# Sixteen small heads through a DRAM scratch: copies by parts and halves, values by fours

### What does this kernel compute?

```python
q = (x @ W_q.T).reshape(B, L, 16, 8); k = ...; v = ...      # L = 256
q = _apply_rope(q, sin, cos); k = _apply_rope(k, sin, cos)
scores  = jnp.einsum('blhd,bshd->bhls', q, k) / math.sqrt(8)
weights = jax.nn.softmax(scores, axis=-1)
out     = jnp.einsum('bhls,bshd->blhd', weights, v).reshape(B, L, 128)
return out @ W_o.T
```

### What does the change do?

The features of q and k are ordered by feature and then head instead of by head and then feature (the weights and rope tables are laid out so ahead of the launch). Each of the six parts is written to the scratch by one DMA as soon as it is made, in three copies; when all six have landed, the stack is read back by four DMAs over 72 rows each, for q and k of heads 0 to 7 first and then of heads 8 to 15, with one semaphore for each half. All sixteen maxima come ahead of the exponentials, the first group's rows being formed and sent between them, by one DMA in place of three. The values of four heads, not two, are multiplied in one step, and the weights of half of the heads go to `qk_cos`. The turns of all engines are another table.

```diff
-C_BESIDE = 12
+C_PARTS = [(2, 0, 0), (2, 1, 0), (4, 0, 1), (5, 0, 2), (4, 1, 1), (5, 1, 2)]
...
-    steps = [("max", n) for n in range(CGROUP)] + [("rows", 0)] + [("max", n) for n in range(CGROUP, C_BESIDE)]
+    steps = [("max", n) for n in range(CGROUP)] + [("neg", 0), ("max", CGROUP), ("max", CGROUP + 1), ("rows", 0)]
+    steps += [("max", n) for n in range(CGROUP + 2, CHEADS)] + [("neg", 1)]
     for k in range(CHEADS):
         steps.append(("weights", k))
-        if C_BESIDE + k < CHEADS:
-            steps.append(("max", C_BESIDE + k))
-        if C_BESIDE + k == CHEADS - 1:
+        if k == 2:
             steps.append(("rows", 1))
-        if k >= 3 and k % 2:
-            steps.append(("values", k // 2 - 1))
-    return steps + [("values", CPAIRS - 1)]
+        if k >= 5 and k % 4 == 1:
+            steps.append(("values", k // 4 - 1))
+    return steps + [("values", CQUADS - 1)]
...
-    bounce = [nc.dram_tensor(f"bounce_{L}", (2, 3, CDH, CHEADS, T), BF16, kind="Internal").ap() for L in range(LANES)]
+    bounce = [nc.dram_tensor(f"bounce_{L}", (2, 3, 3, CDH * CHEADS, T), BF16, kind="Internal").ap() for L in range(LANES)]
...
+        if at % 8 < 4:
+            return qk_cos[L][:, at % 4, :]
         return (probsT if at % 4 < 2 else probs)[L][:, at % 2, :]
...
-                for done, w in ((s_ksplit, 1), (s_qsplit, 0)):
-                    sp.wait_ge(done[L], 5 * i + 5)
-                    for m in range(3):
-                        sp.dma_start(bounce[L][w, m].rearrange("d h n -> h d n"), parts[L][:, w, m, :]).then_inc(
-                            s_bounced[w][L], 16)
-                for w in (1, 0):
-                    sp.wait_ge(s_bounced[w][L], 48 * i + 48)
-                    for m in range(3):
-                        rows = slice(CROWS + 3 * CDH * m, CROWS + 3 * CDH * (m + 1))
-                        src = bounce[L][w].rearrange("m d h n -> (m d) (h n)") if w else bounce[L][w, m].rearrange(
-                            "d h n -> d (h n)").unsqueeze(0).broadcast_to([3, CDH, CHEADS * T])
-                        sp.dma_start(stacks[L][rows, w].rearrange("p h n -> p (h n)"), src).then_inc(s_stack[L], 16)
+                if n < len(C_PARTS):
+                    done, w, m = C_PARTS[n]
+                    sp.wait_ge((s_qsplit, s_ksplit)[w][L], 5 * i + done)
+                    rows = bounce[L][w, m] if w == 0 else bounce[L][w, :, m]
+                    sp.dma_start(rows.rearrange("r p n -> p r n"), parts[L][:, w, m, :].unsqueeze(1).broadcast_to(
+                        [P, 3, T])).then_inc(s_bounced[L], 16)
+                    return
+                if n == len(C_PARTS):
+                    sp.wait_ge(s_bounced[L], 16 * len(C_PARTS) * (i + 1))
+                g = n - len(C_PARTS)
+                heads = slice(CGROUP * g, CGROUP * (g + 1))
+                for w in range(2):
+                    sp.dma_start(stacks[L][CROWS:CSTACK, w, heads, :], bounce[L][w].rearrange(
+                        "a b (d h) n -> (a b d) h n", h=CHEADS)[:, heads, :]).then_inc(s_stack[g][L], 16)
...
-                for m in range(3):
-                    sp.dma_start(stacks[L][m:m + 1, 0, CGROUP * n:CGROUP * (n + 1), :],
-                                 neg_rows[L][2 * CGROUP * m:2 * CGROUP * (m + 1), n, :]).then_inc(s_rows[n][L], 16)
+                sp.dma_start(stacks[L][0:CROWS, 0, CGROUP * n:CGROUP * (n + 1), :], neg_rows[L][:, n, :]).then_inc(
+                    s_rows[n][L], 16)
...
-                if n == 0:
-                    pe.wait_ge(s_stack[L], 16 * STACK_DMAS * (i + 1))
+                if n % CGROUP == 0:
+                    g = n // CGROUP
+                    pe.wait_ge(s_stack[g][L], 16 * STACK_DMAS[g] * (i + 1))
...
-                for at in (2 * n, 2 * n + 1):
+                four = range(4 * n, 4 * n + 4)
+                for at in four:
                     pe.wait_ge(*is_taken(L, i, f"CT{at}"))
```

More of the change, by code:

```diff
@@ L25 @@
 CPAIRS = CHEADS // 2
+CQUADS = CHEADS // 4
 CROWS = 3
@@ L92, in core_c @@
     def core_c():
+        turn = 2
         for part, n in c_steps():
@@ L95, in core_c @@
                 uses.append((f"CS{n}", n % 2))
[L96 to L99, removed]
+            elif part == "rows" and n == 0:
+                uses.append((f"CN{n}", 2))
+            elif part in ("rows", "weights"):
+                uses.append((f"CN{n}" if part == "rows" else f"CT{n}", turn))
+                turn = (turn + 1) % 3
         uses.append(("C.O", 3))
@@ L170 @@
 BEFORE_C = (out_phases("B1") + geglu_phases(1) + [("x_of_B",)] + norm_phases(4)
-            + [("C.qk",), ("C.v",), ("C.split",), ("C.stack",)])
+            + [("C.qk",), ("C.v",), ("C.split",)] + [("C.stack", n) for n in range(len(C_PARTS) + CGROUPS)])
 AFTER_C = [("C.tok",), ("C.norm",), ("C.out",)] + norm_phases(5) + [("D.h",)] + [("D.quant", 0, k) for k in range(4)]
@@ L256 @@
     "sync": {
-        "start": "1 1 2 2 2 1 3 1 3 1 1 1 5 1 4 1 1 2 9 2 8 5 1 1 1 1 1 2 1 1 8 1 3 1 1 2 4 3 5 1 3 1 1 1 1 1",
-        "loop": "69 67 4 26 9 2 68 76 7 1 40 14 1 12",
+        "start": "2 1 6 2 1 1 1 3 2 1 1 5 7 2 1 1 4 2 9 2 2 1 1 1 2 1 1 1 1 1 1 1 2 1 1 4 10 1 3 1 2 1 9",
+        "loop": "60 6 2 2 4 10 13 18 44 60 3 2 2 1 11 4 16 85 48 15",
         "end": (
[4 rows of a table removed]
[4 rows of a table added]
         ),
@@ L266 @@
     "tensor": {
-        "start": "0 2 2 2 4 1 5 2 2 2 1 1 2 6 2 2 1 1 2 3 5 1 2 2 1 1 2 3 1 2 4 1 11 1 13 1 9",
+        "start": "0 1 1 2 1 1 1 8 1 1 1 2 4 1 1 3 1 2 2 1 1 1 3 1 1 1 5 2 2 1 4 1 2 1 1 1 4 1 4 1 10 1 19",
         "loop": (
[4 rows of a table removed]
[5 rows of a table added]
         ),
         "end": (
[4 rows of a table removed]
[4 rows of a table added]
         ),
@@ L281 @@
     "scalar": {
-        "start": "0 1 3 2 1 1 1 1 1 1 2 2 4 1 1 2 1 2 1 1 2 1 3 1 1 2 1 1 2 3 2 1 1 1 2 3 1 2 4 2 6 1 7 1 15 1 7",
+        "start": "0 2 1 1 2 5 1 1 2 3 1 3 4 1 3 2 1 2 1 4 4 2 4 1 5 2 8 2 2 1 7 1 19 1 4",
         "loop": (
[4 rows of a table removed]
[4 rows of a table added]
         ),
         "end": (
[4 rows of a table removed]
[4 rows of a table added]
         ),
@@ L296 @@
     "vector": {
-        "start": "0 2 1 1 5 1 4 2 1 3 2 2 4 1 2 1 1 1 1 1 2 6 1 1 2 1 1 1 1 1 2 3 1 2 2 1 6 1 1 1 28 1 1",
+        "start": "0 2 1 1 3 6 1 2 1 2 2 6 3 2 1 1 2 1 3 1 5 1 1 1 2 1 1 1 4 1 3 1 1 1 6 1 2 1 25 1 2",
         "loop": (
[4 rows of a table removed]
[4 rows of a table added]
         ),
         "end": (
[4 rows of a table removed]
[4 rows of a table added]
         ),
@@ L311 @@
     "gpsimd": {
[L312 to L315, removed]
+        "start": "3 3 4 1 1 1 1 4 1 1 1 1 1 1 2 5 1 2 1 1 2 1 3 1 1 2 1 1 1 1 2 1 8 3 2 1 5 1 4 1 17 1 7",
         "loop": (
-            "10 12 1 6 1 5 2 2 1 2 1 1 9 6 3 2 3 5 3 1 3 5 2 8 1 2 70 7 1 3 2 6 4 22 16 21 2 1 20 5 1 25 2 8 13 "
-            "33 4 3 11 3 4 1 5 2 1 1 2"
+            "10 11 1 1 1 2 2 4 5 4 9 5 3 5 1 2 22 17 3 6 2 1 52 4 1 2 4 3 4 3 2 75 35 1 6 2 3 34 10 2 10 8 6 1 1 "
+            "2 1 3 4 1 1 2 2 2 2"
         ),
         "end": (
[3 rows of a table removed]
[3 rows of a table added]
         ),
@@ L486, in build @@
     s_ksplit = lane_sem("s_ksplit")
-    s_bounced = [lane_sem(f"s_bounced{w}") for w in range(2)]
-    s_stack = lane_sem("s_stack")
+    s_bounced = lane_sem("s_bounced")
+    s_stack = [lane_sem(f"s_stack{g}") for g in range(CGROUPS)]
     s_neg = lane_sem("s_neg")
@@ L531, in build @@
     FIRST_PAIR = {"A": 0, "B0": PAIRS, "B1": 2 * PAIRS}
-    STACK_DMAS = 7
+    STACK_DMAS = [3, 2]
     N_PAIRS = 3 * PAIRS
@@ L654, in phase_step @@
                 sp.wait_ge(s_ksplit[L], 5 * i + 1)
-                sp.dma_start(k_heads[L][0:CROWS].rearrange("p a n -> p (a n)"), a["c_rows"]).then_inc(s_stack[L], 16)
-                for done, w in ((s_ksplit, 1), (s_qsplit, 0)):
-                    sp.wait_ge(done[L], 5 * i + 5)
-                    for m in range(3):
-                        sp.dma_start(bounce[L][w, m].rearrange("d h n -> h d n"), parts[L][:, w, m, :]).then_inc(
-                            s_bounced[w][L], 16)
-                for w in (1, 0):
-                    sp.wait_ge(s_bounced[w][L], 48 * i + 48)
-                    for m in range(3):
-                        rows = slice(CROWS + 3 * CDH * m, CROWS + 3 * CDH * (m + 1))
-                        src = bounce[L][w].rearrange("m d h n -> (m d) (h n)") if w else bounce[L][w, m].rearrange(
-                            "d h n -> d (h n)").unsqueeze(0).broadcast_to([3, CDH, CHEADS * T])
-                        sp.dma_start(stacks[L][rows, w].rearrange("p h n -> p (h n)"), src).then_inc(s_stack[L], 16)
+                n, = args
+                if n == 0:
+                    sp.wait_ge(s_ksplit[L], 5 * i + 1)
+                    sp.dma_start(k_heads[L][0:CROWS].rearrange("p a n -> p (a n)"), a["c_rows"]).then_inc(
+                        s_stack[0][L], 16)
+                if n < len(C_PARTS):
[12 more added lines that the diff above has]
```

(18 more changed lines are left out.)

### What does the profiler show before the change?

The page is one execution under the profiler, slowest core; times in us unless marked ns, Lnnn a source line. Parts: engine busy times, 40 slices in busy tenths (PEclk is TensorE's granted clock), DMA queues, the critical chain, the costliest instruction groups (busy, mean ns, idle before and its releaser), DMA issues. The chain is left out here.

```text
span 5106.1 us, 82121 instructions
## 1 busy us (share of the span) xinstructions
PE 3829.2 (75%) x20833; PEld 2259.4 (44%) x20833; DVE 2954.3 (58%) x8376; ACT 2442.0 (48%) x7044; POOL 820.6 (16%) x968
## 2 busy tenths in 40 slices
PE   4777777777777878778687776777777777786876
PEld 2434444344443444444444443444434444343443
DVE  3556555565565656656556565656556566565654
ACT  2535545355453545545355453554535545454553
POOL 0211102011120211202112021111202112021120
PEclk9878889788897988889788897988979888798987
DMA  2000000000001000000000000000000000000000
GB/s 66 1 28 5 15 17 2 28 4 15 17 1 29 4 25 7 13 17 4 28 5 14 17 3 28 5 15 17 1 28 5 21 11 7 23 4 27 3 14 16
DMA packets 69055, 74.99 MB, mean 15 GB/s; under 512 B 16514, under 2 KB 62956, under 8 KB 63852
## 3 DMA queue, kind: packets, MB, share of 16 engines
q1 hardware_dynamic: 68556, 69.10, 4.8%
HBM read 51.50 MB, written 16.78 MB: 13 GB/s over the span
## 5 line engine op out<-in xcount | busy, mean ns | idle before, releaser
L1039 ACT ACTIVATE probs<-banks,negmax 128x128 f32<-128x128 f32 (+1 forms) x1536 | 626.5, 424 | 403.5 <-DVE negmax L1228 403.5
L1053 ACT ACTIVATE probsT<-banks 128x384 f32<-128x384 f32 (+1 forms) x1056 | 509.8, 526 | 576.4 <-PE banks L847 324.3
L1204 DVE TENSOR_REDUCE neg_c<-banks 128x2 f32<-128x512 f32 x512 | 338.4, 685 | 452.7 <-PE banks L783 440.7
L746 POOL TENSOR_TENSOR probsT<-rz,one_col 128x256 f32<-128x256 f32 x384 | 237.2, 621 | 2235.9 <-DVE rz L1234 2235.9
L783 PE MATMUL banks<-k_heads 75*128 75x256 bf16 x1024 | 256.2, 364 | 343.2 <-DMA k_heads<-bounce 320.3
L847 PE MATMUL banks<-ident,probs 128*128 128x128 f32 x2304 | 362.4, 295 | 191.7 <-DVE qk_sin L1238 181.5
L883 PE MATMUL banks<-wqkv_b,shifted 128*128 128x512 f32 x768 | 411.2, 659 | 49.5 <-DVE shifted L1316 47.8
L1227 DVE TENSOR_REDUCE negmax<-banks 128x1 f32<-128x128 f32 x768 | 219.3, 286 | 394.4 <-PE banks L835 394.1
L709 POOL TENSOR_TENSOR qk_cos<-qk_cos,qk_sin 128x512 f32<-128x512 f32 x256 | 324.3, 1269 | 706.1 <-DVE qk_sin L1335 706.1
L847 PEld LDWEIGHTS banks<-ident,probs 128*128 128x128 f32 x2304 | 272.1, 149 | 305.1 <-issue 257.6
L835 PE MATMUL banks<-kT,qT 64*128 64x128 f32 (+1 forms) x3072 | 392.3, 378 | 0.0
(11 more groups left out here) (172 smaller groups left out, 6994.5 us busy)
## 6 DMA issues: line engine op xcount, KB each, us to landing
k_heads<-bounce SPq DMA_DIRECT2D x192, 192.0 KB
bounce<-probs SPq DMA_DIRECT2D x192, 64.0 KB, 2.1
x_in<-in_x SPq DMA_DIRECT2D x32, 128.0 KB, 2.2
out_x<-x_out SPq DMA_DIRECT2D x32, 128.0 KB, 1.9
k_heads<-neg_rows SPq DMA_DIRECT2D x192, 4.0 KB, 1.7
wqkv_b<-in_wqkv_b SPq DMA_DIRECT2D x1, 1536.0 KB
k_heads<-in_c_rows SPq DMA_DIRECT2D x32, 48.0 KB
wqkv_a<-in_wqkv_a SPq DMA_DIRECT2D x1, 768.0 KB
```

The costliest lines, as they stand in the source:

```text
L746: g.tensor_tensor(spread_rz(L).rearrange("p t (a d) -> p t a d", d=DH), both, one_col[:].unsqueeze(2).unsqueeze(3).broadcast_to([P, NT, 2, ...
L1039: last = f(pair_probs[L][:, b, cols], ps(L, f"S{p}.{a}")[:, cols], ACT.Exp, bias=negmax[L][:, b, t:t + 1], accum_out=z[L][:, b, t:t + 1])
L1053: f(dst, src, func).then_inc(sem_taken(L, name), 1)
L1204: v.tensor_reduce(neg_c[L][:, C_ORDER[n], :], ps(L, name).rearrange("p (t n) -> p t n", t=NT), AX_X, ALU.max, negate=True).then_inc(sem_ta ...
```

### What were the times without the change?

| | |
|---|---|
| time, median of 3 runs | 5109.63 us (5097.71 to 5116.46) |
| profiled execution | 5108.02 us, its span 5106.1 us |
| busy PE (matmul) | 3829.2 us (75%) |
| busy DVE (VectorE) | 2954.3 us (58%) |
| busy ACT (ScalarE) | 2442.0 us (48%) |
| busy POOL (GpSimd) | 820.6 us (16%) |
| granted TensorE clock, mean | 0.86 of full speed |
| DMA: `k_heads<-bounce` | 192 issues of 192.0 KB |
| DMA: `bounce<-probs` (the parts lie in `probs`) | 192 issues of 64.0 KB, median 2.1 us to landing |
| DVE maximum of one head, L1204 | 512 of mean 685 ns, 338.4 us in all |

### Did it help?

The edit saved 6.2% of the run time.

The kernel after takes 4798.89 us (median of 4 runs, 4787.13 to 4804.29), the kernel before beside it 5113.05 us: a ratio of 0.9385, interval 0.9356 to 0.9415. The profiled execution has a span of 4799.1 us, 307.0 us less than before.

The account below looks back on a forecast made before the run. TensorE, the busiest engine, was taken to stand still for the stack where the change acts, 320.3 us in all. The sum was 5110 - 160 (wait) - 20 (clock) + 20 (new order) = 4950 us, range 4840 to 5070 us.

Parts of the forecast that it names:

- 210 from the wait: First maximum of each batch: starting earlier saves some 210 us of the 320 us wait for the stack over 32 batches.
- 50 for other waits: TensorE: other waits of the fixed order take up part of the 210 us saved, so only 160 us is counted on.
- 20 from the clock: After the shorter pause the clock sinks less, which may add 20 us of gain.
- the 20 us charged: Attention steps: maxima no longer beside the first exponentials, and new turns altering every other wait, together cost 20 us.
- the pause for the stack bounds this stage: TensorE stands still before each batch's first maximum, 10 us for each of 32 batches, 320.3 us; fixed order prevents filling it.
- the maxima could start 6 to 7 us earlier: In the batch shown, early writes and half-stack reads let the maxima start near 603 us, not 609.77 us.
- reads over 24 rows of 8 KB make the tail: Late stack reads: these rows leave a few DMA engines with a tail, share 0.18 and 74 GB/s.
- The way to the other side: Tripled writes of 512-byte rows crowd the DMA engines, separated maxima and exponentials add 2 us per batch: 5175 us; slower 0.09.

### Why was the prediction wrong: right cause, gain cut too far?

The main cause of the 6.15% (5113.05 to 4798.89 us) is that TensorE no longer stands still for the stack that comes through the DRAM scratch: that wait was 320.3 us, 10 us in each of 32 batches, and is 0.4 us. The new copies alone, in the old order of steps and turns, bring the kernel to 0.9492 of its time (0.9431 to 0.9553) and the wait to 76.2 us. The new steps and turns take what is left of the wait and add about 1.1% (to 0.9385, 0.9356 to 0.9415).

The prediction, 4950 us with a range of 4840 to 5070 us, had the cause and the direction; its sum had a gain of 160 us, and 314 us were measured. Counted by the ratios, copies first, the copies gave about 260 us where the sum had 180 (210 from the wait, less 50 for other waits, and 20 from the clock), and the new order (steps and turns) gave about 55 us where the sum had a cost of 20. The two steps that failed are the 50 us taken off and the 20 us charged.

- **That the pause for the stack bounds this stage, and that the fixed order keeps the other lane from filling it: right for the old order.** With only the copies changed, TensorE's idle time fell by 236.8 us and its wait for the stack by 244.1 us; its idle time elsewhere moved by 7 us.

- **That the maxima could start 6 to 7 us earlier: right for the copies, slightly low.** The first maximum came 19.5 us after the first copy of a stack, that of its constant rows; with the new copies alone it comes 11.9 us after it, 7.6 us earlier. 32 times 7.6 us is 243 us, as much as the wait fell, and 34 us more than the 210 of the sum. In the kernel after it comes at 14.2 us, behind work of the other lane.

- **That reads over 24 rows of 8 KB make the tail: wrong in the mechanism.** Reads of 24 rows of 8 KB without a broadcast take 7.3 us in the new kernel and 6.9 us in the old one, against 11.1 us with it. The late part of the old reads kept a share of 0.18 to 0.21 of the DMA engines busy, with 3.0 packets in flight on average, and 3 of 16 is 0.19; the old source of q was 8 rows repeated three times. With q alone written threefold and read back plainly, the share of the reads was 0.72 to 0.84 with 12.1 packets in flight, the wait fell by 138 us, and the time by 2.3%. The Trainium skill, page "DMA: Bandwidth & Descriptors", section "Why a DMA increments its semaphore by 16 and not by 1", says that a copy issued this way runs on the largest number of engines, up to 16, that divides the slowest dimension of both sides. By that rule a source that begins with a dimension of 3 gets 3 engines, and 24 or 72 rows get 12, a share of 0.75; the shares and the packets in flight here agree with both, though no trace here names the engines.

- **"I count on 160, because other waits of the fixed order take up part": the first step that failed.** With the new copies alone, idle time of TensorE outside the wait for the stack was 963.9 us, before 956.6 us: other waits took up 7 us of a fall of 244, where 50 had been set aside from 210. In the old order no other wait took the place of this one, so nearly all that the copies saved came through to the end.

- **That a clock that sinks less may add 20 us: it rose, but its worth was not measured by itself.** With the new copies alone the mean granted clock was 0.884 to 0.890, and 0.858 to 0.871 in the kernel before on the same chip. Of the 260 us, the waits leave about 23 that they do not account for.

- **"The maxima no longer run beside the first exponentials, and the new turns alter every other wait; I charge 20 us for both": the second step that failed, with the wrong sign.** Three things came together, and none had been priced. The new order brings TensorE to the first maximum only 14.2 us after the first copy of the stack, with the other lane's work ahead of it, so the rest of the wait vanished; even with the old copies this order lowers the wait from 320.3 to 145.4 us and the time to 0.966. The values by fours overlap further on TensorE (below). Against these, idle time outside the wait for the stack rose by some 120 us (963.9 to 1084.1 us). From the copies alone to the kernel after, the wait gave 76, busy time 80, and idle time elsewhere took 120: 35 us of span, as the two spans say (4834.2 and 4799.1 us). The two ran on different chips, and that of the first had the kernel before 24 to 28 us faster than it was elsewhere; the ratios, which leave this out, give about 55 us. The gains of the two halves of the change do not add (5.1% and 3.4% alone, 6.15% together), because both shorten the same wait: alone they take 244 and 175 us of its 320.

- **The way to the other side, that threefold writes crowd the DMA engines: not seen.** With the new copies alone the writes take 4.7 us from the first to the last packet in place of 3.7 us (medians of the batches), but they start before all parts are made, and the reads start 0.5 us earlier than before.

The new order also moved TensorE's other waits, some up and some down: that for GpSimd's `qk_cos` rose from 8.9 to 72.4 us and that for VectorE's `ff_h` from 4.7 to 72.8 us, while that for VectorE's `qk_sin` fell from 181.5 to 100.4 us. In the view of waits (total us, times, longest us), for the kernel before:

```profile
PE banks L847 <- DVE qk_sin L1238: 181.5, 159, 2.2
...
PE banks L877 <- POOL qk_cos L719: 8.9, 10, 5.4
...
PE banks L877 <- DVE ff_h L572: 4.7, 3, 2.3
```

and for the kernel after:

```profile
PE banks L856 <- DVE qk_sin L1247: 100.4, 115, 2.2
PE banks L886 <- DVE ff_h L574: 72.8, 57, 2.9
PE banks L886 <- POOL qk_cos L726: 72.4, 46, 2.5
```

The busy time of the values shows what the fours do. In the view of lines, busy us and mean ns of one, for the kernel before:

```profile
L814 PE MATMUL banks<-probsT,v_c 128*32 128x256 f32 x1024 | 150.0, 418 | 0.0
L814 PE MATMUL banks<-probs,v_c 128*32 128x256 f32 x1024 | 145.6, 408 | 0.4 <-ACT probs L1053 0.4
```

and for the kernel after:

```profile
L823 PE MATMUL banks<-qk_cos,v_c 128*32 128x256 f32 x1024 | 70.9, 396 | 3.4 <-ACT qk_cos L1062 0.2
L823 PE MATMUL banks<-probsT,v_c 128*32 128x256 f32 x512 | 69.4, 393 | 0.2 <-ACT probs L1062 0.2
L823 PE MATMUL banks<-probs,v_c 128*32 128x256 f32 x512 | 69.4, 393 | 0.0
```

One matmul lasts about as long as before, but 2048 of them cover 209.7 us and not 295.6 us: on average 3.9 of them overlap, where 2.9 did. The four heads of a step write to four different groups of 32 rows, where the two of before wrote to two; whether the groups or the longer run make the overlap was not tried. The difference is 85.9 of the 114.6 us by which TensorE is less busy. With the old copies put back into the kernel after, the values cover 207.2 us, so the gain comes from the steps and not from the scratch.

What stays open: how the gain of the new order is shared between steps and turns, since turns carried over from another step list are only one table of many (with the old turns carried over, the kernel after took 4882.01 us, a ratio of 0.9588); and why the kernel before with q alone written threefold and the kernel before with all new copies but one wait for the whole stack lie 1.4% apart. Their spans differ by 55.5 us: 34.4 in the wait for the stack and 23.3 in busy time, less 2.2 in idle time elsewhere. The second had a mean granted clock of 0.877 and the first of 0.865, but what sets that was not tried. Nor was the kernel after run without the halves alone. Its first maximum starts 14.2 us after the first copy and its whole stack is there at 14.0 us, so the halves may be worth little there, while in the old order they gave 1.4%; with one wait for the whole stack and reads of 24 rows together it lost 1.4%.

### What carries over to other kernels?

When one wait of the bottleneck engine comes once per batch behind a fixed order, what shortens it can come through nearly in full: here 237 of 244 us did. A discount for other waits needs a wait that the trace shows to be near. Two changes that shorten the same wait do not add, and of that wait the second gets only what is left. Where a DMA runs long at a low share of the engines, look at the shape of both its sides before the sizes: writing three copies of q to DRAM, at three times the bytes, and reading them plainly was cheaper here than reading one copy three times in one transfer (a ratio of 0.9767).

### What did the runs show of the hardware that was not expected?

The repeated source cost more than the tripled bytes: q's and k's reads, six of 192 KB in packets of 8 KB both times, took 11.1 us with the broadcast and 6.9 us without it, while threefold writes of all parts, in the old order of steps, took 1.0 us more than the writes of before. (In the kernel after with the old single writes these took 2.7 us and not 3.7 us; why was not tried.) Four times the packets in flight were not four times the rate: in the kernel before, a packet of 8 KB took 311 ns in the late part, with three in flight, and 569 ns with some twelve (medians). And matmuls with 32 output rows each overlapped further when four heads in place of two stood in one run: 209.7 us against 295.6 us for the same 2048.
